# K products by arriving rows, a pipelined first norm with its bias in the product, and a feed forward of alternating small pieces

**Profile.** The page is one execution under the profiler, slowest core; times in us unless marked ns, Lnnn a source line. Parts: engine busy times, 40 slices in busy tenths (PEclk is TensorE's granted clock), DMA queues, the critical chain, the costliest instruction groups (busy, mean ns, idle before and its releaser), DMA issues.

```text
span 2180.0 us, 37785 instructions; the slowest of 8 cores (2148.3 to 2180.0 us)
## 1 busy us (share of the span) xinstructions
PE 1753.8 (80%) x11440; PEld 750.6 (34%) x11490; DVE 1448.9 (66%) x2525; ACT 991.9 (46%) x1833; POOL 617.2 (28%) x366
## 2 busy tenths in 40 slices
PE   3997499999898999999999996636668877868755
PEld 1443144334333334334344432213223333333322
DVE  1347467777767767677767735884778787687762
ACT  0354267777767666676777771002322322322200
POOL 2000007999999988940000002220000000000000
PEclk9999599999999989999999998767879988989977
DMA  9888434665565658643433426442001103104131
GB/s 155 202 240 248 116 61 93 122 129 118 119 126 113 122 101 132 114 77 56 59 47 59 57 35 191 144 126 83 0 10 30 39 0 116 39 0 126 29 106 58
DMA packets 248058, 207.13 MB, mean 95 GB/s; under 512 B 193977, under 2 KB 214458, under 8 KB 247354
## 3 DMA queue, kind: packets, MB, share of 16 engines
q1 hardware_dynamic: 216762, 150.17, 29.9%
q0 software_dynamic: 31104, 54.54, 12.7%
HBM read 143.31 MB, written 52.96 MB: 90 GB/s over the span
## 4 chain that ended last, share of the span: by engine, by line
PE 53%; DVE 18%; issue 10%; DMA 8%; ACT 7%; SPq 2%; another core or an unknown queue 1%; DVEq 0%; ACTq 0%; POOL 0%; POOLq 0%
PE pss L453 9%; PE psc L530 7%; PE pss L1012 6%; DMA wst<-w_in 6%; PE pss L419 5%; PE pss L1029 5%; PE psm L536 5%; PE pss L461 5%; PE pss L473 3%; DVE acc L1153 3%; DVE h L1131 2%; PE psc L1029 2%; PE pss L435 1%; DVE mx L695 1%; ACT h L1079 1%
## 5 line engine op out<-in xcount | busy, mean ns | idle before, releaser
L610 ACT ACTIVATE pt<-pss 128x512 bf16<-128x512 f32 x1024 | 559.9, 596 | 264.9 <-PE pss L473 161.3
L695 DVE TENSOR_REDUCE mx<-pss 128x1 f32<-128x512 f32 (+4 forms) x688 | 380.9, 584 | 126.1 <-PE pss L419 71.4
L692 DVE TENSOR_REDUCE mx<-pss 128x1 f32<-128x512 f32 (+4 forms) x576 | 321.3, 583 | 156.5 <-PE pss L435 103.7
L1012 PE MATMUL pss<-xqt,w1q 128*128 128x512 bf16 x995 | 253.2, 412 | 107.5 <-DVE h L1131 105.4
L453 PE MATMUL pss<-qt,kt 64*128 64x512 bf16 x1024 | 286.6, 388 | 39.0 <-ACT pt L610 27.4
L419 PE MATMUL pss<-kt,qt 64*128 64x512 bf16 x1024 | 273.6, 391 | 24.2 <-DVE mx L695 16.0
L1079 ACT ACTIVATE h<-pss,cbi,cw 128x512 f32<-128x512 f32 x128 | 98.7, 777 | 419.6 <-PE pss L1012 353.8
L461 PE MATMUL pss<-mrow,sel 64*128 64x512 bf16 (+3 forms) x1392 | 258.9, 326 | 0.0
L1029 PE MATMUL pss<-w2s,xq 128*128 128x512 fp8e4 x768 | 218.5, 395 | 28.8 <-DVE y L1201 13.0
L799 POOL TENSOR_SCALAR wst<-wst 128x1024 f32<-128x1024 f32 x64 | 232.2, 3628 | 10.6 <-POOL wst L797 10.6
L536 PE MATMUL psm<-pt,onesb 128*64 128x512 bf16 x1024 | 202.7, 393 | 0.0
(11 more groups left out here) (168 smaller groups left out, 2323.4 us busy)
## 6 DMA issues: line engine op xcount, KB each, us to landing
wst<-w_in SPq DMA_DIRECT2D x64, 512.0 KB, 5.1
wst<-w_in POOLq DMA_DIRECT2D x64, 512.0 KB, 5.2
w2s<-w2q_d SPq DMA_DIRECT2D x32, 512.0 KB, 3.6
f_d<-fbuf SPq DMA_DIRECT2D x64, 192.0 KB, 2.1
cb<-f_d SPq DMA_DIRECT2D x64, 192.0 KB, 6.1
u_d<-pw SPq DMA_DIRECT2D x64, 192.0 KB, 6.0
xr<-x_in SPq DMA_DIRECT2D x16, 512.0 KB, 3.8
x_d<-xr SPq DMA_DIRECT2D x16, 512.0 KB, 2.6
```

The lines of the kernel that those rows point to most:

```text
L610: e.activation(self.pt[:, o:o + 512], self.ebank(j), AF.Exp).then_inc(s["e_done"], 1)
L692: r = e.reduce_max(self.mx[:, o + c:o + c + 1], b[:, 0:k], axis=AX)
L695: r = e.reduce_max(self.mx[:, n:n + 1], b[:, k:512], axis=AX)
L1012: m = e.matmul(self.f1bank(f), self.w1q[:, kc * DH + hc * 128: kc * DH + hc * 128 + 128], self.xqt[:, kc * S + b * 512: kc * S + b * 512 + ...
```

**Timings so far.**

| what | value |
|---|---|
| time, median of 3 executions (lowest, highest) | 2243.78 us (2170.8, 2255.85) |
| the profiled execution's own time | 2181.55 us |
| its span, slowest core (all cores) | 2180.0 us (2148.3 to 2180.0) |
| busy, share of the span | TensorE 80%, VectorE 66%, ScalarE 46%, GpSimd 28% |
| mean granted TensorE clock of the eight cores | 0.905 to 0.916 |
| 50 to 100 us (projections): TensorE busy, matmuls | 49.8 us, 230 |
| 1400 to 1450 us (first norm): busy TensorE, VectorE; clock | 28.1, 42.2 us; 0.76 |
| 1500 to 1600 us (first block, no second product): busy TensorE, VectorE, ScalarE; clock | 58.5, 74.1, 36.2 us; 0.82 |
| 1800 to 1900 us (both products): the same | 82.8, 74.3, 30.4 us; 0.93 |
| TensorE waits: for the first x columns | 34.9 us, once |
| TensorE waits: for VectorE's last tap of a hidden tile | 105.4 us in 38 |
| TensorE waits: output product for VectorE's residual sum | 44.7 us in 12 |
| TensorE waits: for the last transposed tile of the first norm | 31.6 us, once |
| TensorE waits: for the row maxima of a block | 29.9 us in 4 |

**Reference program.**

```
# per core: x (2048, 1024), 16 heads of 64, hidden width 4096
Q, K, V = x @ Wq.T, x @ Wk.T, x @ Wv.T
rel_idx = clip(j - i, -32, 32) + 32
scores = (Q.K + Q.rel_k[rel_idx]) / 8
attn = softmax(scores)
ctx = attn @ V + sum_j attn[i, j] * rel_v[rel_idx[i, j]]
x = layernorm(x + ctx @ Wo.T + b_o)
# feed forward: 8-bit activations, ternary weights
act_quant(x)    = round(x * 127 / max|x| of the row) * max|x| / 127
weight_quant(w) = clip(round(w / mean|w|), -1, 1) * mean|w|
h = act_quant(x) @ weight_quant(w1).T
h = silu(depthwise_conv1d(h along the sequence, 3 taps, conv_w, conv_b))
out = layernorm(x + act_quant(h) @ weight_quant(w2).T)
```

**Change tried.**

- The first eight K groups are computed together, one in each PSUM bank, walking over the eight row parts of the weight as parts and columns arrive.
- The relative key products of the first pair move from the start of the attention to projection group 80, their copies into ScalarE's weight stream and their way through DRAM to GpSimd's queue. The zeros for DRAM are written after the x columns have landed.
- The output bias is split into three bf16 parts and added by one more matmul for each 512 columns of the output product. There are five residual buffers instead of three, and the first two are loaded before the attention ends.
- The first norm is software-pipelined over tiles, with two buffers for its statistics. ScalarE does the normalising and the scaling for the rounding. The halo products start once 13 tiles are transposed.
- In the feed forward, pieces of one hidden tile (eight matmuls) alternate with pieces of eight matmuls of the second product. Three hidden tiles of the next block are issued around a block's scale.
- Silu works on 1024 elements at a time instead of 2048. The maximum of absolute values becomes an Abs on ScalarE and an elementwise maximum on VectorE. The second norm's application goes to ScalarE, and VectorE's work is interleaved in a new order.

```diff
@@ -26,6 +26,7 @@
 USLOT = 4 * 128 * (LP + 1)
 FSLOT = 8 * 128 * LP
 SB_BYTES = 212832
+F0_AT = 80
...
-        self.xr = [at("xr%d" % i, D, F32, o_a + o * K) for i, o in enumerate((24, 0, 4))]
-        self.bob = at("bob", D, F32, o_a + 28 * K)
+        self.xr = [at("xr%d" % i, D, F32, o) for i, o in enumerate(
+            (o_w + 4 * K, o_w + 8 * K, o_a, o_a + 4 * K, o_a + 8 * K))]
...
+        e.wait_ge(s["x_in3"], 32)
         for i in range(2):
...
+        part(self.wk, self.wk_in, 0, "wk_in0")
+        columns(0, 0, "x_in0a")
+        part(self.wk, self.wk_in, 1, "wk_in1")
+        columns(0, 1, "x_in0b")
+        part(self.wk, self.wk_in, 2, "wk_in2")
+        part(self.wk, self.wk_in, 3, "wk_in3")
+        for nb in range(1, 4):
             for i in range(2):
-                e.dma_start(out=bass.AP(self.xt, i * 4 * S + nb * 512, [[KC * S, 128], [S, 4], [1, 512]]),
-                            in_=bass.AP(self.xt_in, i * 512 * S + nb * 512, [[S, 128], [128 * S, 4], [1, 512]])
-                            ).then_inc(s["x_in%d" % nb], 16)
-
-        weight(self.wk, self.wk_in, "wk_in")
-        columns(0)
-        columns(1)
-        columns(2)
-        columns(3)
+                columns(nb, i, "x_in%d" % nb)
...
+        e.wait_ge(s["z_out"], 16 * 5)
+        for hp in range(2):
+            e.wait_ge(s["f0"], 2 * hp + 2)
+            self.rel_out(e, 0, hp, s["f0_out"])
+        e.wait_ge(s["f0_out"], 32)
+        e.wait_ge(s["cb_set"], 1)
+        self.rel_back(e, 0, s["c0_skew"])
...
     def pe_proj(self, e):
...
+        for kc in range(KC):
+            if kc % 2 == 0:
+                e.wait_ge(s["wk_in%d" % (kc // 2)], 16)
+            if kc % 4 == 0:
+                e.wait_ge(s["x_in0" + "ab"[kc // 4]], 16)
+            for p in range(8):
+                m = e.matmul(self.bank(p), self.wk[:, kc * D + p * 128: kc * D + p * 128 + 128],
+                             self.xt[:, kc * S: kc * S + 512], start=(kc == 0), stop=(kc == KC - 1))
+                if kc == KC - 1:
+                    m.then_inc(s["proj_ps"], 1)
+        for i in range(8, 96):
+            if i == F0_AT:
+                for k in range(4):
+                    self.pe_rel0(e, k)
+            n = i + 4 if i >= F0_AT else i
+            if F0_AT <= n - 8 < F0_AT + 4:
+                e.wait_ge(s["f0"], n - 8 - F0_AT + 1)
+            else:
+                self.proj_free(e, n - 8 if n - 8 < F0_AT else n - 12)
+            o = self.bank(n % 8)
             if i < 64:
...
+    def pe_rel0(self, e, k):
+        s = self.sem
+        n = F0_AT + k
+        self.proj_free(e, n - 8)
+        if k == 0:
...
+        for j in range(2):
+            q = self.q0(0) + (k % 2 * 2 + j) * 128
+            m = e.matmul(self.bank(n % 8)[:, j * WIN:(j + 1) * WIN], self.qt[hs, q:q + 128], self.gk[hs, :],
+                         start=(j == 0), stop=(j == 1))
+        m.then_inc(s["f0_ps"], 1)
+
...
+            if 44 <= i < 48:
+                k = i - 44
+                e.wait_ge(s["f0_ps"], k + 1)
+                e.activation(self.fbuf[:, 2 * k * WIN:2 * k * WIN + 2 * WIN],
+                             self.bank((F0_AT + k) % 8)[:, 0:2 * WIN], AF.Copy).then_inc(s["f0"], 1)
...
         e.wait_ge(s["c_ready"], 1)
         e.wait_ge(s["c_ident"], 1)
         e.wait_ge(s["a_set"], 1)
-        for i in range(4):
-            self.pe_rel(e, 0, i)
         for T in range(NSTEP + 1):
...
     def gp_oproj(self, e):
...
-        e.dma_start(out=self.cw[:, :], in_=self.cw_in[:, :]).then_inc(s["cwb_in"], 16)
-        e.dma_start(out=self.cbi[:, :], in_=self.cb_in[:, :]).then_inc(s["cwb_in"], 16)
+        e.memset(self.ones3[:, :], 1.0)
+        e.memset(self.bo3[:, :], 0.0).then_inc(s["bo"], 1)
+        e.wait_ge(s["bo"], 1)
+        e.wait_ge(s["bo_in"], 16)
+        for i in range(2):
+            part = self.bop[:, i * D:(i + 1) * D]
+            e.tensor_copy(part, self.bob[:, :]).then_inc(s["bo"], 1)
+            e.wait_ge(s["bo"], 3 * i + 2)
+            e.tensor_copy(self.bo3[32 * i:32 * i + 1, :], part[32 * i:32 * i + 1, :]).then_inc(s["bo"], 1)
+            e.wait_ge(s["bo"], 3 * i + 3)
+            e.tensor_sub(self.bob[:, :], self.bob[:, :], part).then_inc(s["bo"], 1)
+            e.wait_ge(s["bo"], 3 * i + 4)
+        e.tensor_copy(self.bo3[64:65, :], self.bob[64:65, :]).then_inc(s["bo"], 1)
...
+    def sp_oproj(self, e):
+        s = self.sem
+        for m in range(3):
+            e.wait_ge(s["w_out%d" % m], 16 * ((66 - m) // 3))
+        e.dma_start(out=self.bob[:, :], in_=bass.AP(self.bo_in, 0, [[0, 128], [1, D]])).then_inc(s["bo_in"], 16)
+        e.wait_ge(s["bo"], 8)
+        self.sp_x(e, 0)
+        self.sp_x(e, 1)
+        e.wait_ge(s["av"], NPAIR)
+        for tt in range(2, 5):
+            self.sp_x(e, tt)
...
         for tt in range(NT):
-            e.wait_ge(s["n1"], 9 * tt + 6)
-            e.dma_start(out=self.x1_d[tt * 128:(tt + 1) * 128, :],
-                        in_=self.xr[tt % 3][:, :]).then_inc(s["x1_out%d" % (tt % 3)], 16)
-            e.wait_ge(s["n1"], 9 * tt + 9)
+            m = tt % 5
+            e.wait_ge(s["xh"], tt + 1)
+            e.dma_start(out=self.x1_d[tt * 128:(tt + 1) * 128, :], in_=self.xr[m][:, :]).then_inc(s["x1_out%d" % m], 16)
...
     def pe_oproj(self, e):
...
             if tt >= 3:
                 e.wait_ge(s["z"], tt - 2)
             for hf in range(2):
                 for kc in range(KC):
-                    m = e.matmul(self.pss[tt % 3][:, hf * 512:(hf + 1) * 512],
+                    e.matmul(self.pss[tt % 3][:, hf * 512:(hf + 1) * 512],
                                  self.qt[:, kc * S + tt * 128: kc * S + tt * 128 + 128],
                                  self.wo[:, kc * D + hf * 512: kc * D + hf * 512 + 512],
-                                 start=(kc == 0), stop=(kc == KC - 1))
+                                 start=(kc == 0), stop=False)
+                m = e.matmul(self.pss[tt % 3][:, hf * 512:(hf + 1) * 512], self.ones3[:, :],
+                             self.bo3[:, hf * 512:hf * 512 + 512], start=False, stop=True)
             m.then_inc(s["o_ps"], 1)
...
+    def dve_sum1(self, e, tt):
+
+        s = self.sem
+        x = self.xr[tt % 5][:, :]
+        e.wait_ge(s["o_ps"], tt + 1)
+        e.wait_ge(s["xr_in%d" % (tt % 5)], 16 * (tt // 5 + 1))
+        e.tensor_add(x, self.pss[tt % 3][:, :], x).then_inc(s["z"], 1)
+        e.wait_ge(s["z"], tt + 1)
+        e.bn_stats(self.st1(tt, 0, 6), x[:, 0:512])
+        e.bn_stats(self.st1(tt, 6, 6), x[:, 512:1024]).then_inc(s["bn"], 1)
+        e.wait_ge(s["bn"], 2 * tt + 1)
+        e.bn_aggr(self.st1(tt, 12, 2), self.st1(tt, 0, 12).rearrange("p (a c) -> p a c", c=6)).then_inc(s["bn"], 1)
+
+    def dve_inv1(self, e, tt):
+        s = self.sem
+        e.wait_ge(s["sd1"], tt + 1)
+        e.reciprocal(self.st1(tt, 15), self.st1(tt, 14)).then_inc(s["n1"], 1)
+        e.wait_ge(s["n1"], 5 * tt + 1)
+        e.scalar_tensor_tensor(self.st1(tt, 16), self.st1(tt, 12), -1.0, self.st1(tt, 15), ALU.mult,
+                               ALU.mult).then_inc(s["n1"], 1)
+
+    def dve_scale1(self, e, tt):
+        s = self.sem
+        e.wait_ge(s["xh"], tt + 1)
+        e.tensor_reduce(self.st1(tt, 17), self.xr[tt % 5][:, :], axis=AX, op=ALU.max,
+                        apply_absolute_value=True).then_inc(s["n1"], 1)
+        e.wait_ge(s["n1"], 5 * tt + 3)
+        e.tensor_scalar(self.st1(tt, 18), self.st1(tt, 17), 1e-5, 1.0 / 127.0, ALU.max, ALU.mult).then_inc(s["n1"], 1)
+        e.wait_ge(s["n1"], 5 * tt + 4)
+        e.tensor_scalar(self.st1(tt, 20), self.st1(tt, 18), self.sw[:, 0:1], None, ALU.mult)
+        e.reciprocal(self.st1(tt, 19), self.st1(tt, 18)).then_inc(s["n1"], 1)
+
+    def dve_quant1(self, e, tt):
+        s = self.sem
+        e.wait_ge(s["qt1"], tt + 1)
+        if tt >= 2:
+            e.wait_ge(s["xqt%d" % (tt % 2)], 16 * (tt // 2))
+        e.tensor_scalar(self.xq[:, tt % 2 * D: tt % 2 * D + D], self.qtmp[:, tt % 2 * D: tt % 2 * D + D], RND_C,
...
     def dve_norm1(self, e):
...
-            e.tensor_scalar(st[:, 18:19], st[:, 16:17], self.sw[:, 4:5], None, ALU.mult).then_inc(s["n1"], 1)
-            e.wait_ge(s["n1"], k + 7)
-            e.tensor_scalar(st[:, 19:20], st[:, 17:18], 127.0, None, ALU.mult).then_inc(s["sc1"], 1)
-            e.wait_ge(s["sc1"], tt + 1)
-            e.tensor_scalar(self.qtmp[:, :], x, st[:, 19:20], RND_C, ALU.mult, ALU.add).then_inc(s["n1"], 1)
-            e.wait_ge(s["n1"], k + 8)
-            if tt >= 2:
-                e.wait_ge(s["xqt%d" % (tt % 2)], 16 * (tt // 2))
-            e.tensor_scalar(q, self.qtmp[:, :], RND_C, st[:, 18:19], ALU.subtract, ALU.mult).then_inc(s["n1"], 1)
+        for i in range(NT + 2):
+            if 1 <= i <= NT:
+                self.dve_inv1(e, i - 1)
+            if i < NT:
+                if i >= 2:
+                    e.wait_ge(self.sem["n1"], 5 * (i - 1))
+                    self.dve_quant1(e, i - 2)
```

(275 more changed lines are left out.)

251 lines of the change are left out of this document (99 added, 152 removed).

**Effect.** Faster: a run takes 7.0% less time than it did.

The changed kernel is faster by 7.0%: the ratio to the kernel before is 0.9298, with a 95% interval from 0.9262 to 0.9333. Its median of four executions is 2036.65 us (2020.29 to 2089.1), against 2209.74 us for the kernel before. The medians contain executions in which one die was held at a lower granted clock, which the ratios leave out; the profiled execution of one experiment (VectorE's order put back) was such a one too, and only its waits and its first block are read.

A forecast was written before the change was run, and what follows sets the result against it. Three serial stretches were taken as bounds: ScalarE's stream and a DRAM trip, VectorE's first norm, VectorE and TensorE in the feed forward. Gains of 160 us from 2181.55 gave about 2020, plus 10 for hand-overs: 2030 us, range 1960 to 2110.

The forecast's parts named there:

- The end: Last second product and its tail: 25 us less, where a weight load no longer waits behind an output.
- The total: Whole kernel: 2030 us predicted, between 1960 and 2110 us in 8 of 10 cases; faster by over 2% at 0.93.
- The start of the attention: Before the attention: DRAM round trip leaves the path, ScalarE's stream still ends near 231 us; 10 us less.
- The first norm: First norm, VectorE's serial chain: 40 us from shorter tiles, 10 more from overlapped halo products and first loads.
- the tile: First norm: about 9 us for each of 16 tiles falls to about 6.5 us as ScalarE takes two passes; 40 us.
- The overlapped halo products: First norm: these and the first loads, overlapped, give 10 us more.
- The feed forward: Feed forward: 30 us less in the first block, 45 in the three others, 25 at the end; 100 us together.
- hand-overs: Feed forward: five hand-overs of each hidden tile between engines take back 10 us.
- The way to the other side: Feed forward: TensorE's clock stays at half speed under alternating pieces, ending near 2270 us; slower by over 2% at 0.02.

**Why the prediction was right, and where it wasn't.**

**The main cause.** The kernel gained 7.0% mostly in the feed forward, 97.8 of 147 us on the median core. About a third of that, 31.8 us, lies behind the last block's scale and has a cause of its own (**The end**, below). The rest came because two changes to VectorE's work met: a lighter load (the maxima of absolute values) and an order in which no long piece of work stands ahead of the operation that frees a PSUM bank. With the reductions alone put back, the kernel lost 60 us; with TensorE's and VectorE's old orders put back and the light load kept, it lost 47 us. In the first block each alone is worth nearly nothing: 114.1 us before, 109.8 us with the new order and the old reductions, 114.2 us with the light load and the old orders, 83.5 us with both. With VectorE's old order alone it took 114.4 us and with TensorE's alone 83.4 us, so here only VectorE's order counts. The hidden tiles go round three PSUM banks, and in the first block TensorE stood 3.5 us for one in the variant with both old orders, behind pairs of first taps and maxima, and 3.8 us in the variant with the reductions of 3.67 us. Those reductions are more work and a longer piece at once; how much of the 60 us is the work and how much the length of the piece stays open. Silu in smaller pieces and the second norm on ScalarE were not put back alone either; with both old orders the smaller silu pieces made the first block no shorter than before.

**The total.** The forecast was 2030 us, the profiled execution took 2023.0 us, and 2020.29 us was the quickest timed one. The median of all four, 2036.65 us, lies in the range as well. That the sum came so close is in part luck: the first norm fell short by 12 us, the start and the end gave some us more than counted, and the sum of the feed forward hides a loss of 27 us that nobody had put in.

**The start of the attention.** Forecast 10 us: the copies and the trip through DRAM go, ScalarE's stream sets the time. Measured 11.3 us between the first uninterrupted work of the attention (244.65 and 233.36 us on the profiled cores) and 11.7 us at its end. The stream ended at 231 us before and 232 us after, as forecast. Starting the K products with the first arriving rows left no mark in that chain; the kernel with that part alone undone wasn't run.

**The first norm.** Forecast 50 us, of which 40 by shortening a tile from 9 to 6.5 us; measured 37.6 us. The term that was mis-sized is the tile: it takes 7.3 us instead of the forecast 6.5 us. Handing two passes to ScalarE removed them from VectorE, but VectorE then stood 1.3 us in every tile for ScalarE's copy, since it asked for it right after its input was ready. From the first residual sum to the last rounded tile the stage went from 146.4 to 119.4 us, 27 us instead of 40. With the rounded product moved behind the next tile's sum, the stage from the first output product to the first hidden tile took 111.9 instead of 129.3 us. The forecast counted what left VectorE and left out that a pipeline over tiles needs distance as well. The overlapped halo products (small products for the columns at a block's borders that the three-tap convolution needs) and earlier loads, forecast at 10 us, were sized well: the gap from the last rounded tile to the first hidden tile fell from 13.0 to 3.3 us on the slowest cores.

**The feed forward.** Forecast 30 us in the first block, 45 in the three next and 25 at the end, 100 in all. Measured on the profiled cores 30.6, 40.8 and 31.8 us. The sizes are right and the account behind them is not, so the agreement is in part luck. The account priced operations, and laid 10 us aside for hand-overs. Two terms are missing:

- VectorE's order. With it alone put back the kernel lost 87 us; with the reductions alone put back it lost 60 us.
- TensorE's small pieces. The sum gave them no cost. With TensorE's long pieces alone put back the kernel became 27 us faster, at 0.9174 of the kernel before instead of 0.9298. A piece of eight matmuls of the second product waits for two tiles just rounded, and the next hidden tile, which comes behind it in TensorE's program, waits with it. Long pieces only in the half of the block where VectorE rounds gave back 20 of the 27 us: the wait for roundings fell from 42.5 to 4.9 us, while that for last taps rose from 10.1 to 31.1 us.

So a loss of 27 us was hidden within a stage that came out as forecast.

**The end.** The gain of the last stretch was forecast as 25 us and came to 31.8. It hardly depends on the orders or the reductions: 114.6 us before, 82.8 to 88.2 us in the changed kernel and in four variants of it. The forecast's step was that a weight load no longer waits behind an output, and the kernel before shows that wait in this stretch:

```profile
PE pss L1029 <- DMA w2s<-w2q_d: 11.0, 1, 11.0
```

The wait is gone in the changed kernel, and so are 13.0 us in which TensorE waited twice for VectorE's additions of the second product. None of these was put back alone.

**The way to the other side.** The forecast's strongest rival was that TensorE's clock stays at half speed under alternating pieces, with 2270 us as the end. It didn't: from 1750 to 1785 us of the changed kernel the granted clock is 1.00, that is 2.4 GHz, and from 1800 to 1900 us it is 0.95 against 0.93 before. In that stretch, in the second half of a block, TensorE is busy for 34.3 of 35 us. The chain of waits in that half:

```profile
1744.62 1.73 PE pss L1142 x8
1748.07 1.73 PE pss L1142 x8
1751.52 1.73 PE pss L1142 x8
```

One hidden tile and eight matmuls of the second product every 3.45 us make 216 ns for each of 16 matmuls, as in the projections (217 ns). In that half the alternation has no visible price for each change between the two products.

**What to carry to other kernels.**

With few banks in a ring, look at what stands on the consumer between the arrival of a tile and the operation that frees its bank, and keep that piece short. Less load on the consumer can be worth little before that: here, with the old orders, it gave nothing in the first block and 8 to 11 us in each later one. On an engine that takes its work in the order of its program, a small piece that waits for a fresh input stops everything behind it, so put work that is ready first and the piece that waits later. When work is handed to another engine, ask for its result one step later than it can be ready; here one moved line was worth 17 us of the stage.

**What the runs showed of the hardware.**

VectorE's scaling of 1024 f32 values in the first norm took 752 ns at the least, 1432 ns at the median and 2461 ns at the most in the kernel before. Twelve of the 16 ran beside one of GpSimd's bias additions and took 1244 to 2461 ns; the four that met none took 752 to 754 ns. Each of the twelve lasted 0.55 us longer than it overlapped with the addition. One of the long ones:

```profile
1351.71 2.34 POOL L884 TENSOR_TENSOR xr<-xr,bob 128x1024 f32<-128x1024 f32 x1 [2.52 <-DMA xr<-x_in]
...
1352.18 2.43 DVE L958 TENSOR_SCALAR qtmp<-xr,st 128x1024 f32<-128x1024 f32 x1
```

So about 0.65 us of the mean of 1397 ns was the neighbour, 10 us over the 16 tiles. Not all of VectorE's work was held up: the row reductions of the same stage (L948) ran beside the additions for up to 0.64 us and took 1220 ns with and without them. The Trainium skill, "SBUF — State Buffer", section "SBUF: two separate sides", says that VectorE and GpSimd share a pair of ports under an exclusive lock, which VectorE takes for some kinds of its operations only, and that the one that starts later is fully blocked. The long instruction agrees: it ends 0.56 us after GpSimd's, less than the 752 ns that it takes alone, as far as GpSimd's spans can be read.

The granted clock was lower where TensorE waited more. In the first block it was 0.81 in the kernel before, 0.80 with the reductions put back and 0.83 with both old orders, and 0.93 in the changed kernel. So 10 of the 31 us between the changed kernel and the one with both old orders are TensorE's matmuls running quicker, busy for 66.4 us instead of 76.6 us; the other 21 us are waits, 22.3 us instead of 43.1 us. In the first block's chain of waits a tile of eight matmuls takes 1.90 us in the changed kernel and up to 3.54 us in the kernel before, nearly twice as long.
